# Gate and up of the expert MLP with the expert's weights as stationary operand

## The chip, the cores and the metric

The kernel runs on one core of a Trainium2 chip. The metric is the device time of one execution in microseconds. Two executions of the kernel before took 453.4 and 459.5 us (median 456.45).

## The reference

One transformer layer on 2 x 1024 tokens of width 256, all in float32. First a gated linear attention with eight heads in chunks of 128 tokens, then a mixture of eight experts, on which the change acts:

```python
probs = softmax(x @ router_w.T)
w = _top_p_weights(probs, 0.9)          # weights of the kept experts, 0 for the others
for e in range(8):
    g = silu(x @ gate_w[e].T)           # 256 -> 512
    u = x @ up_w[e].T                   # 256 -> 512
    y = (g * u) @ down_w[e].T           # 512 -> 256
    out = out + y * w[:, e:e + 1]
```

Each token keeps the experts that its probabilities need to pass 0.9, so that the number of tokens of an expert depends on the data.

## The kernel before

**Stages.** The attention runs over eight chunks and writes normalised tokens to DRAM (`token_rows`, 256 values and eight expert weights to a row). Then the router's result is turned into lists: for each expert the tokens that keep it, cut in tiles of 128 (at least five tiles to an expert; a list's unused places point to empty rows). The expert stage goes through all tiles in order. The tile counts lie in registers; each expert has three tiles written out and a loop for the rest, and the experts go in pairs, since weights have two buffers.

**One tile.** GpSimd gathers 128 rows into `xg` (line 271). VectorE copies them to `xcur` (`take`, line 856). TensorE transposes the two halves of 128 columns into PSUM (`turn_x`, line 1183). To multiply float32 values exactly enough, each operand is split in two float32r parts: ScalarE writes the high part (`xhi`, line 487), VectorE the rest (`xlo`, line 861). A product is the sum of three: high by high, high by low, low by high. `products` (line 1159) takes the pairs of `x_parts`: stationary `xhi` or `xlo` (128 x 128, tokens as columns), moving 512 columns of `whi` or `wlo`. Gate is six such matmuls into `pG`, up six into `pU`, with tokens on the output's partitions. ScalarE takes silu of gate (`gact`, line 485), VectorE multiplies it by the token's weight and by up in one instruction (`hid`, line 887). Since down needs the hidden dimension on partitions, TensorE transposes `hid` in four pieces (`turn_h`, line 1190, into `pHT`), and ScalarE and VectorE split it into `hhi` (line 482) and `hlo` (line 875). `down` is twelve matmuls of 256 moving columns into `pY`. ScalarE copies that to `ybuf` (line 500), and GpSimd adds the rows to the output in DRAM by an indirect DMA (`scatter`, line 282).

**Order.** Each engine has its instructions written in order by hand, one tile behind another: TensorE's `pe_tile(i)` does the transposes of the hidden tile i - 1, gate(i), up(i), the transposes of x for i + 1, and down(i - 1). VectorE's `vec_tile(i)` does `hlo` of i - 1, `hid` of i, `xlo` of i + 1, the copy of the next tile's weights (`wcur`, line 863), `take` for i + 2 and the index copy for the gather of i + 4 (`idx_g`, line 829). ScalarE's `act_tile(i)` does `hhi`, `gact`, `xhi`, and at the end `sum_out`, which copies the scatter's indices (`idx_s`, line 497) and evicts `pY`. A scatter waits until the one before it has landed (line 278).

**Work for the next expert.** In the first tiles of an expert ScalarE splits the next expert's raw weights into `whi` (line 316, tiles 0 to 2) and VectorE into `wlo` (line 531, tiles 1 to 3). After the tiles 0 to 3 VectorE also marks the list of the expert after that: `mark_tiles`, `mark_tokens` (line 804) and two of `mark_places` (line 809). In the first tile TensorE builds the next list between gate and up, and VectorE writes it (lines 816 and 819).

Of the kernel before, what the change touches and what calls it, by code (L numbers as in the profile page):

```python
# [5 lines left out]
def gla_moe_layer(nc, x, Wq, Wk, Wkg1, Wkg2, bkg2, Wv, Wg, bg, Wo, rw, gate_w, up_w, down_w, out):  # L6
# [14 lines left out]
    F32 = mybir.dt.float32  # L21
    ALU = mybir.AluOpType
    ACT = mybir.ActivationFunctionType
    AX = mybir.AxisListType
    P = 128
    NB, T, D = 2, 1024, 256
# [4 lines left out]
    KD = D // P  # L31
    R = 16
    E = 8
# [10 lines left out]
    I = 512  # L44
    IC = I // P
    WN = KD * I
    ROW = D + E
    SPLIT = 3
    MINT = SPLIT + 2
    LAG = 4  # L50
# [5 lines left out]
    with ExitStack() as ctx:  # L56
        def sb(name, shape, dt=F32):
            return ctx.enter_context(nc.sbuf_tensor(name, shape, dt))

        def sem(name):  # L60
            return ctx.enter_context(nc.semaphore(name))
# [8 lines left out]
        ident = sb("ident", [P, P]); upto = sb("upto", [P, P])  # L70
# [33 lines left out]
        raw = sb("raw", [P, 3 * WN])  # L104
        whi = [sb(f"whi{q}", [P, 3 * WN], F32R) for q in range(2)]; wlo = [sb(f"wlo{q}", [P, 3 * WN], F32R) for q in range(2)]
        flat = sb("flat", [P, E * NT + NT + 2 * LAG], U32); idx_g = sb("idx_g", [P, 2], U32); idx_s = sb("idx_s", [P, 2], U32)
        xg = sb("xg", [P, 2 * ROW]); xcur = sb("xcur", [P, ROW]); wcur = sb("wcur", [P, E])
        xhi = sb("xhi", [P, KD * P], F32R); xlo = sb("xlo", [P, KD * P], F32R)
        gact = sb("gact", [P, I]); hid = sb("hid", [P, I]); hhi = sb("hhi", [P, I], F32R); hlo = sb("hlo", [P, I], F32R)
        ybuf = sb("ybuf", [P, 2 * D])  # L110
# [3 lines left out]
        pS = ctx.enter_context(nc.psum_tensor("pS", [P, 1024], F32))  # L114
        pX = ctx.enter_context(nc.psum_tensor("pX", [P, 512], F32))
        pQK = ctx.enter_context(nc.psum_tensor("pQK", [P, 512], F32))
        pZ = ctx.enter_context(nc.psum_tensor("pZ", [P, 512], F32))
        pGate = ctx.enter_context(nc.psum_tensor("pGate", [P, 512], F32))
        pVY = ctx.enter_context(nc.psum_tensor("pVY", [P, 512], F32))
# [31 lines left out]

            "whi_d wlo_d "

            "idx_g_d idx_s_d gathered0 gathered1 take_d xT_ps xhi_d xlo_d wcur_d g_ps gact_d u_ps hid_d hidT_ps hhi_d hlo_d y_tile_ps y_tile_d scattered "

            "turn_pool scatter_turn turn_vec turn_act all_done "
        )
        S = {name: sem(name) for name in names.split()}
        block = ctx.enter_context(nc.Block())

        pG = pS[:, 0:I]; pU = pS[:, I:2 * I]; pXT = pX; pHT = pQK; pY = pVY
        pSlot = pO[:, 0:E * (NT + 1)].rearrange("p (c t) -> p c t", c=E); pList = pZ[:, 0:NT]
        scores = pS[:].rearrange("p (u r l i) -> p u r l i", u=2, r=2, l=2)
        pOut = pO[:].rearrange("p (l b i) -> p l b i", l=2, b=NB)
# [134 lines left out]
        def _(e):  # L299
# [177 lines left out]


            def act_tile(i, first, split=None):
                if not first:  # L480
                    e.wait_ge(S["hidT_ps"], i)
                    e.activation(hhi[:], pHT[:], ACT.Copy).then_inc(S["hhi_d"], 1)  # L482
                    e.wait_ge(S["hid_d"], i)
                e.wait_ge(S["g_ps"], i + 1)
                e.activation(gact[:], pG[:], ACT.Silu).then_inc(S["gact_d"], 1)  # L485
                e.wait_ge(S["xT_ps"], i + 2)
                e.activation(xhi[:], pXT[:, 0:KD * P], ACT.Copy).then_inc(S["xhi_d"], 1)  # L487
                if split is not None:
                    split_hi(*split)
                if not first:  # L490
                    sum_out(i)


            def sum_out(i):
                e.wait_ge(S["scatter_turn"], i)
                e.sem_inc(S["turn_act"], 1)
                e.activation(idx_s[:, bass.ds((i + (LAG - 1)) & 1, 1)], flat[:, bass.ds(i + (LAG - 1), 1)], ACT.Copy).then_inc(S["idx_s_d"], 1)  # L497
                e.wait_ge(S["y_tile_ps"], i)
                e.sem_inc(S["turn_act"], 1)
                e.activation(ybuf[:, bass.ds(((i + (LAG - 1)) & 1) * D, D)], pY[:, 0:D], ACT.Copy).then_inc(S["y_tile_d"], 1)  # L500

            def act_pair(pr, first, more):
                for q in range(2):
# [10 lines left out]
                act_pair(pr, False, True)  # L514
            act_pair(E // 2 - 1, False, False)
            n_tiles = e.value_load(starts[0:1, E:E + 1], min_val=MINT * E, max_val=NT * E)
            e.wait_ge(S["hidT_ps"], n_tiles)
            e.activation(hhi[:], pHT[:], ACT.Copy).then_inc(S["hhi_d"], 1)
            sum_out(n_tiles)

            e.wait_ge(S["scatter_turn"], n_tiles + 1)
# [5 lines left out]
        def _(e):  # L527
# [279 lines left out]
            def mark_places(ei, half):  # L807
                t0, n = half * (NT // 2), NT // 2
                e.tensor_tensor(place_hot[:, t0 * P:(t0 + n) * P].rearrange("p (t s) -> p t s", t=n),
                                slot_place[:, bass.ds(ei * NT + t0, n)].unsqueeze(2).broadcast_to([P, n, P]),  # L810
                                iota_b[:].unsqueeze(1).broadcast_to([P, n, P]), ALU.is_equal).then_inc(S["place_hot_d"], 1)
# [23 lines left out]
            src, k, turns = tiles_f[0], 1, 0  # L835
            while k < E:
                dst = tiles_f[(turns + 1) % 2]
# [4 lines left out]
                src, k = dst, 2 * k  # L842
# [16 lines left out]
            def vec_x(i):  # L859
                e.wait_ge(S["xhi_d"], i + 1)  # L860
                e.tensor_tensor(xlo[:], pXT[:, 0:KD * P], xhi[:].bitcast(F32), ALU.subtract).then_inc(S["xlo_d"], 1)  # L861
                e.wait_ge(S["take_d"], i + 3)
                e.tensor_copy(wcur[:], xcur[:, D:ROW]).then_inc(S["wcur_d"], 1)

# [5 lines left out]
                next_gather(i + 2, lists)  # L870


            def vec_ht(i):
                e.wait_ge(S["hhi_d"], i)
                e.tensor_tensor(hlo[:], pHT[:], hhi[:].bitcast(F32), ALU.subtract).then_inc(S["hlo_d"], 1)  # L875

            def vec_tile(ei, i, first, lists, list_at=None, split=None):
                if not first:  # L880
                    vec_ht(i)
                if split is not None:
                    split_lo(*split)
                e.wait_ge(S["wcur_d"], i + 1)
                e.wait_ge(S["gact_d"], i + 1)
                e.wait_ge(S["u_ps"], i + 1)
                e.scalar_tensor_tensor(hid[:], gact[:], wcur[:, bass.ds(ei, 1)], pU[:], ALU.mult, ALU.mult).then_inc(S["hid_d"], 1)  # L887
                e.wait_ge(S["hid_d"], i + 1)
                vec_x(i + 1)
                if list_at is not None:  # L890
                    write_list(ei + 1, list_at)
                vec_take(i + 2, lists)
# [19 lines left out]
            take(0, first=True)  # L912
            next_gather(2, 1)
            vec_x(0)
            mark_places(1, 1)
            vec_take(1, 1)
            vec_pair(0, True, True)
# [1 line left out]
                vec_pair(pr, False, True)  # L919
            vec_pair(E // 2 - 1, False, False)  # L920
            n_tiles = e.value_load(starts[0:1, E:E + 1], min_val=MINT * E, max_val=NT * E)
            vec_ht(n_tiles)

            e.wait_ge(S["take_d"], n_tiles + 4)
            take(n_tiles + 2)
            next_gather(n_tiles + 4, E)
# [2 lines left out]
        def _(e):  # L929
# [12 lines left out]
            for k in range(KD):  # L942
                last = e.matmul(pQK[:, k * HALF:(k + 1) * HALF], wkg1T[:, k * P:(k + 1) * P], wkg2[:], start=True, stop=True)
# [212 lines left out]
            def products(dst, parts, done):  # L1156
                last = None
                for m, (a, w) in enumerate(parts):
                    last = e.matmul(dst, a, w, start=(m == 0), stop=(m == len(parts) - 1))  # L1159
                last.then_inc(S[done], 1)  # L1160


            def x_parts(q, m):
                for k in range(KD):
                    c = slice(k * P, (k + 1) * P)
                    w = slice(m * WN + k * I, m * WN + (k + 1) * I)
                    yield xhi[:, c], whi[q][:, w]
                    yield xhi[:, c], wlo[q][:, w]
                    yield xlo[:, c], whi[q][:, w]

            def h_parts(q):
                for k in range(IC):
# [11 lines left out]
                last.then_inc(S["xT_ps"], 1)  # L1184


            def turn_h(i):
                e.wait_ge(S["hid_d"], i)
                for k in range(IC):
                    last = e.transpose(pHT[:, k * P:(k + 1) * P], hid[:, k * P:(k + 1) * P], ident[:])  # L1190
                last.then_inc(S["hidT_ps"], 1)


            def down(i, q):
                e.wait_ge(S["hlo_d"], i)
                e.wait_ge(S["y_tile_d"], i + 1)
                products(pY[:, 0:D], list(h_parts(q)), "y_tile_ps")


            def pe_tile(i, q, q_before, first, next_list=None):  # L1200
                if not first:
                    turn_h(i)
                e.wait_ge(S["xlo_d"], i + 1)
                if not first:
                    e.wait_ge(S["gact_d"], i)
                products(pG, list(x_parts(q, 0)), "g_ps")
                if next_list is not None:
                    build_list(next_list)
                products(pU, list(x_parts(q, 1)), "u_ps")
                turn_x(i + 1)  # L1210
                if not first:
                    down(i, q_before)
# [16 lines left out]
                pe_pair(pr, False, True)  # L1229
            pe_pair(E // 2 - 1, False, False)  # L1230
            n_tiles = e.value_load(starts[0:1, E:E + 1], min_val=MINT * E, max_val=NT * E)
            turn_h(n_tiles)
            down(n_tiles, 1)


# [31 lines left out]
```

## Time and profile before

| | |
|---|---|
| two executions | 453.4 and 459.5 us, median 456.45 |
| profiled execution | 454.13 us, span 452.4 us |
| TensorE busy (PE), its weight loads (PEld) | 411.2 us (91%), 338.6 us (75%) |
| VectorE, ScalarE, GpSimd busy | 284.7, 210.0, 143.5 us |
| mean granted TensorE clock | 0.967 |
| chain that ended last | PE 41%, DMA 36%, issue 10%, DVE 6% |

The device time is the span and 1.7 us around it. Busy shares are means over the attention (up to about 177 us) and the expert stage. Matmuls overlap in the pipeline, so the time that one costs is read from the starts of consecutive ones, not from its duration. PE is matmuls, PEld the loads of the stationary operand, DVE VectorE, ACT ScalarE, POOL GpSimd. Form `128*128 128x512` in a row means a stationary operand of 128 x 128 and 512 moving columns.

### The profile page before, as it was taken

Reading aid. Unit: us, or ns where it says so; the run is one execution under the profiler, and the core shown is the slowest. Engines: PE = TensorE matmul, PEld = TensorE weight load, DVE = VectorE, ACT = ScalarE, POOL = GpSimd, SP = SyncE. Lnnn points to the kernel's source line nnn. Section 1 sums busy time; section 2 is a strip of 40 time slices with the busy share of each in tenths; the row PEclk is TensorE's granted clock in tenths of the full one; section 3 lists DMA queues with packets and bytes.
Section 4 is the critical chain, followed back from the end, with each engine's and each line's share of the span. In section 5 each row is a group of like instructions: output and inputs, shape, how many; then the busy total and the mean of one; then the engine's idle time right before and its main releaser. Section 6 shows DMA issues by size and latency. Waiting matters only on the chain.

```text
span 452.4 us, 9493 instructions
## 1 busy us (share of the span) xinstructions
PE 411.2 (91%) x2809; PEld 338.6 (75%) x2810; DVE 284.7 (63%) x681; ACT 210.0 (46%) x478; POOL 143.5 (32%) x132
## 2 busy tenths in 40 slices
PE   7999999999997975999999999999999999999920
PEld 6866777777774873788888878877888878888820
DVE  3598778668568566574775855845865846645420
ACT  1667565665763210444644535534535525444410
POOL 3000000000000003154545635635445636455553
PEclk9999999999998798899999999999999999999995
DMA  6600011011001034054362262443262443332430
GB/s 191 242 1 25 25 46 46 0 46 46 23 25 46 25 70 134 25 138 99 60 190 47 43 186 49 110 118 51 56 186 47 102 128 55 53 55 43 64 55 15
DMA packets 29097, 33.59 MB, mean 74 GB/s; under 512 B 5894, under 2 KB 23248, under 8 KB 29072
## 3 DMA queue, kind: packets, MB, share of 16 engines
q0 software_dynamic: 9792, 13.12, 17.0%
q1 hardware_dynamic: 17296, 19.08, 12.6%
q10 hardware_dynamic: 1984, 1.08, 0.9%
q8 instruction: 12, 0.20, 0.2%
q14 instruction: 13, 0.11, 0.1%
HBM read 23.06 MB, written 10.95 MB: 75 GB/s over the span
## 4 chain that ended last, share of the span: by engine, by line
PE 41%; DMA 36%; issue 10%; DVE 6%; ACT 3%; POOLq 2%; POOL 1%; DVEq 0%; ACTq 0%
DMA out_dram<-ybuf,idx_s 32%; PE pS L1159 7%; PE pVY L933 6%; DMA xg<-token_rows,idx_g 3%; PE pS L956 3%; PE pZ L933 3%; PE pGate L933 3%; PE pQK L933 3%; PE pVY L1159 3%; PE pS L938 2%; PE pO L1019 2%; PE pX L1052 2%; PE pO L1002 1%; PE pX L1038 1%; PE pQK L1190 1%
## 5 line engine op out<-in xcount | busy, mean ns | idle before, releaser
L271 POOL DMA_INDIRECT xg<-token_rows,idx_g x54 | 57.9, 1073 | 192.7 <-DVE idx_g L829 178.4
L282 POOL DMA_INDIRECT out_dram<-ybuf,idx_s x50 | 81.2, 1624 | 109.6 <-ACT idx_s L497 54.6
L1159 PE MATMUL pS<-whi,xhi 128*128 128x512 f32 x196 | 83.2, 424 | 1.0 <-DVE xlo L861 1.0
L1159 PE MATMUL pS<-wlo,xhi 128*128 128x512 f32 x196 | 78.3, 400 | 0.0
L1159 PE MATMUL pS<-whi,xlo 128*128 128x512 f32 x196 | 78.3, 400 | 0.0
L1159 PE MATMUL pVY<-whi,hhi 128*128 128x256 f32 x196 | 59.1, 302 | 5.0 <-DVE hlo L875 5.0
L1159 PE MATMUL pVY<-wlo,hhi 128*128 128x256 f32 x196 | 55.2, 282 | 0.0
L1159 PE MATMUL pVY<-whi,hlo 128*128 128x256 f32 x196 | 55.1, 281 | 0.0
L887 DVE SCALAR_TENSOR_TENSOR hid<-gact,wcur,pS 128x512 f32<-128x512 f32 x49 | 36.5, 745 | 23.6 <-PE pS L1159 23.4
L856 DVE COPY xcur<-xg 128x264 f32 (+1 forms) x52 | 16.8, 323 | 49.6 <-DMA xg<-token_rows,idx_g 33.8
L485 ACT ACTIVATE gact<-pS 128x512 f32<-128x512 f32 x49 | 29.3, 598 | 32.5 <-PE pS L1159 32.5
L1159 PEld LDWEIGHTS pS<-whi,xlo 128*128 128x128 f32 x196 | 37.4, 191 | 8.9
L1159 PEld LDWEIGHTS pS<-whi,xhi 128*128 128x128 f32 x196 | 37.4, 191 | 7.9 <-issue 1.3
L875 DVE TENSOR_TENSOR hlo<-pQK,hhi 128x512 fp32r<-128x512 f32 x49 | 33.7, 687 | 14.3 <-ACT hhi L482 12.4
L1159 PEld LDWEIGHTS pS<-wlo,xhi 128*128 128x128 f32 x196 | 37.6, 192 | 6.6
L1159 PEld LDWEIGHTS pVY<-whi,hhi 128*128 128x128 f32 x196 | 36.9, 188 | 7.0 <-DVE hlo L875 4.6
L487 ACT ACTIVATE xhi<-pX 128x256 fp32r<-128x256 f32 x49 | 18.9, 385 | 48.9 <-PE pX L1183 48.8
L1159 PEld LDWEIGHTS pVY<-whi,hlo 128*128 128x128 f32 x196 | 37.0, 189 | 0.0
L1159 PEld LDWEIGHTS pVY<-wlo,hhi 128*128 128x128 f32 x196 | 37.0, 189 | 0.0
L482 ACT ACTIVATE hhi<-pQK 128x512 fp32r<-128x512 f32 x48 | 28.6, 597 | 7.3 <-issue 5.3
L1190 PE MATMUL pQK<-ident,hid 128*128 128x128 f32 x196 | 29.7, 274 | 2.2 <-issue 1.4
L531 DVE TENSOR_TENSOR wlo<-raw,whi 128x1024 fp32r<-128x1024 f32 x24 | 29.2, 1216 | 1.6 <-ACT whi L316 1.6
(169 smaller groups left out, 714.5 us busy)
## 6 DMA issues: line engine op xcount, KB each, us to landing
raw<-in_L_ffn_gate_w_dram SPq DMA_DIRECT2D x8, 512.0 KB, 3.7
raw<-in_L_ffn_up_w_dram SPq DMA_DIRECT2D x8, 512.0 KB, 4.6
raw<-in_L_ffn_down_w_dram SPq DMA_DIRECT2D x8, 512.0 KB, 6.5
out_dram<-x SPq DMA_DIRECT2D x8, 256.0 KB, 2.1
token_rows<-x2n SPq DMA_DIRECT2D x8, 256.0 KB, 2.2
xs<-in_L_attn_x_dram SPq DMA_DIRECT2D x2, 768.0 KB, 7.5
xg<-token_rows,idx_g POOLq DMA_INDIRECT x54
out_dram<-ybuf,idx_s POOLq DMA_INDIRECT x50, 3.8
```

The costliest lines, as they stand in the source:

```text
L271: e.indirect_dma_start(out=xg[:, u * ROW:(u + 1) * ROW], out_offset=None, in_=rows[:, :], in_offset=bass.IndirectOffsetOnAxis(ap=idx_g[:, ...
L282: e.indirect_dma_start(out=sums[:, :], out_offset=bass.IndirectOffsetOnAxis(ap=idx_s[:, u:u + 1], axis=0), in_=ybuf[:, u * D:(u + 1) * D], ...
L482: e.activation(hhi[:], pHT[:], ACT.Copy).then_inc(S["hhi_d"], 1)
L485: e.activation(gact[:], pG[:], ACT.Silu).then_inc(S["gact_d"], 1)
L487: e.activation(xhi[:], pXT[:, 0:KD * P], ACT.Copy).then_inc(S["xhi_d"], 1)
L531: e.tensor_tensor(wlo[q][:, m * WN:(m + 1) * WN], raw[:, m * WN:(m + 1) * WN], whi[q][:, m * WN:(m + 1) * WN].bitcast(F32), ALU.subtract). ...
L856: e.tensor_copy(xcur[:], xg[:, bass.ds((i & 1) * ROW, ROW)]).then_inc(S["take_d"], 1)
L875: e.tensor_tensor(hlo[:], pHT[:], hhi[:].bitcast(F32), ALU.subtract).then_inc(S["hlo_d"], 1)
L887: e.scalar_tensor_tensor(hid[:], gact[:], wcur[:, bass.ds(ei, 1)], pU[:], ALU.mult, ALU.mult).then_inc(S["hid_d"], 1)
L933: last = e.matmul(dst, lhs(k), rhs(k), start=(k == 0), stop=(k == KD - 1))
L1159: last = e.matmul(dst, a, w, start=(m == 0), stop=(m == len(parts) - 1))
L1190: last = e.transpose(pHT[:, k * P:(k + 1) * P], hid[:, k * P:(k + 1) * P], ident[:])
```

## The change

Gate and up swap their operands: a block of 128 x 128 of the expert's weights is stationary, and the 128 tokens of `xhi` or `xlo` move. The output has the hidden dimension on partitions and tokens in the free dimension, 128 columns to a chunk, and `pG` and `pU` hold the four chunks side by side. `hid` comes out as down needs it, so `turn_h` and `pHT` go, and `hhi` and `hlo` are made from `hid` in SBUF. Since tokens no longer lie on the partitions of `hid`, the token's weight is copied to a column of its own (`wtile`) and applied by ScalarE's eviction of `pY`. The order on ScalarE and VectorE changes with it: `hhi` comes after `xhi`, once down of the tile before has finished with `hhi`; `hlo` follows `xlo`; `wtile` waits for the eviction of the tile before, and `wcur`, `take` and the gather's index follow it.

```diff
...
@@ -477,18 +477,23 @@
 
 
             def act_tile(i, first, split=None):
-                if not first:
-                    e.wait_ge(S["hidT_ps"], i)
-                    e.activation(hhi[:], pHT[:], ACT.Copy).then_inc(S["hhi_d"], 1)
-                    e.wait_ge(S["hid_d"], i)
                 e.wait_ge(S["g_ps"], i + 1)
                 e.activation(gact[:], pG[:], ACT.Silu).then_inc(S["gact_d"], 1)
+                e.wait_ge(S["u_ps"], i + 1)
                 e.wait_ge(S["xT_ps"], i + 2)
                 e.activation(xhi[:], pXT[:, 0:KD * P], ACT.Copy).then_inc(S["xhi_d"], 1)
+                take_hid(i + 1, first)
                 if split is not None:
                     split_hi(*split)
                 if not first:
                     sum_out(i)
+
+
+            def take_hid(i, first=False):
+                if not first:
+                    e.wait_ge(S["y_tile_ps"], i - 1)
+                e.wait_ge(S["hid_d"], i)
+                e.activation(hhi[:], hid[:], ACT.Copy).then_inc(S["hhi_d"], 1)
 
 
             def sum_out(i):
@@ -496,8 +501,9 @@
                 e.sem_inc(S["turn_act"], 1)
                 e.activation(idx_s[:, bass.ds((i + (LAG - 1)) & 1, 1)], flat[:, bass.ds(i + (LAG - 1), 1)], ACT.Copy).then_inc(S["idx_s_d"], 1)
                 e.wait_ge(S["y_tile_ps"], i)
+                e.wait_ge(S["wtile_d"], i)
                 e.sem_inc(S["turn_act"], 1)
-                e.activation(ybuf[:, bass.ds(((i + (LAG - 1)) & 1) * D, D)], pY[:, 0:D], ACT.Copy).then_inc(S["y_tile_d"], 1)
+                e.activation(ybuf[:, bass.ds(((i + (LAG - 1)) & 1) * D, D)], pY[:, 0:D], ACT.Copy, scale=wtile[:]).then_inc(S["y_tile_d"], 1)
 
             def act_pair(pr, first, more):
                 for q in range(2):
@@ -514,8 +520,6 @@
                 act_pair(pr, False, True)
             act_pair(E // 2 - 1, False, False)
             n_tiles = e.value_load(starts[0:1, E:E + 1], min_val=MINT * E, max_val=NT * E)
-            e.wait_ge(S["hidT_ps"], n_tiles)
-            e.activation(hhi[:], pHT[:], ACT.Copy).then_inc(S["hhi_d"], 1)
             sum_out(n_tiles)
 
             e.wait_ge(S["scatter_turn"], n_tiles + 1)
@@ -859,6 +863,9 @@
             def vec_x(i):
                 e.wait_ge(S["xhi_d"], i + 1)
                 e.tensor_tensor(xlo[:], pXT[:, 0:KD * P], xhi[:].bitcast(F32), ALU.subtract).then_inc(S["xlo_d"], 1)
+
+
+            def vec_weights(i):
                 e.wait_ge(S["take_d"], i + 3)
                 e.tensor_copy(wcur[:], xcur[:, D:ROW]).then_inc(S["wcur_d"], 1)
 
@@ -870,23 +877,30 @@
                 next_gather(i + 2, lists)
 
 
-            def vec_ht(i):
+            def vec_hid(i):
                 e.wait_ge(S["hhi_d"], i)
-                e.tensor_tensor(hlo[:], pHT[:], hhi[:].bitcast(F32), ALU.subtract).then_inc(S["hlo_d"], 1)
+                e.tensor_tensor(hlo[:], hid[:], hhi[:].bitcast(F32), ALU.subtract).then_inc(S["hlo_d"], 1)
+
+
+            def tile_weight(ei, i):
+                e.wait_ge(S["wcur_d"], i + 1)
+                e.wait_ge(S["y_tile_d"], i + LAG)
+                e.sem_inc(S["turn_vec"], 1)
+                e.tensor_copy(wtile[:], wcur[:, bass.ds(ei, 1)]).then_inc(S["wtile_d"], 1)
+                e.wait_ge(S["wtile_d"], i + 1)
 
 
 
             def vec_tile(ei, i, first, lists, list_at=None, split=None):
-                if not first:
-                    vec_ht(i)
                 if split is not None:
                     split_lo(*split)
-                e.wait_ge(S["wcur_d"], i + 1)
                 e.wait_ge(S["gact_d"], i + 1)
                 e.wait_ge(S["u_ps"], i + 1)
-                e.scalar_tensor_tensor(hid[:], gact[:], wcur[:, bass.ds(ei, 1)], pU[:], ALU.mult, ALU.mult).then_inc(S["hid_d"], 1)
-                e.wait_ge(S["hid_d"], i + 1)
+                e.tensor_tensor(hid[:], gact[:], pU[:], ALU.mult).then_inc(S["hid_d"], 1)
                 vec_x(i + 1)
+                vec_hid(i + 1)
+                tile_weight(ei, i)
+                vec_weights(i + 1)
                 if list_at is not None:
                     write_list(ei + 1, list_at)
                 vec_take(i + 2, lists)
@@ -912,6 +926,7 @@
             take(0, first=True)
             next_gather(2, 1)
             vec_x(0)
+            vec_weights(0)
             mark_places(1, 1)
             vec_take(1, 1)
             vec_pair(0, True, True)
@@ -919,8 +934,6 @@
                 vec_pair(pr, False, True)
             vec_pair(E // 2 - 1, False, False)
             n_tiles = e.value_load(starts[0:1, E:E + 1], min_val=MINT * E, max_val=NT * E)
-            vec_ht(n_tiles)
-
             e.wait_ge(S["take_d"], n_tiles + 4)
             take(n_tiles + 2)
             next_gather(n_tiles + 4, E)
@@ -1160,13 +1173,16 @@
                 last.then_inc(S[done], 1)
 
 
-            def x_parts(q, m):
-                for k in range(KD):
-                    c = slice(k * P, (k + 1) * P)
-                    w = slice(m * WN + k * I, m * WN + (k + 1) * I)
-                    yield xhi[:, c], whi[q][:, w]
-                    yield xhi[:, c], wlo[q][:, w]
-                    yield xlo[:, c], whi[q][:, w]
+            def hidden(dst, q, m, done):
+                for c in range(IC):
+                    for k in range(KD):
+                        x = slice(k * P, (k + 1) * P)
+                        w = slice(m * WN + k * I + c * P, m * WN + k * I + (c + 1) * P)
+                        out_c = dst[:, c * P:(c + 1) * P]
+                        e.matmul(out_c, whi[q][:, w], xhi[:, x], start=(k == 0), stop=False)
+                        e.matmul(out_c, whi[q][:, w], xlo[:, x], start=False, stop=False)
+                        last = e.matmul(out_c, wlo[q][:, w], xhi[:, x], start=False, stop=(k == KD - 1))
+                last.then_inc(S[done], 1)
 
             def h_parts(q):
                 for k in range(IC):
@@ -1184,29 +1200,22 @@
                 last.then_inc(S["xT_ps"], 1)
 
 
-            def turn_h(i):
-                e.wait_ge(S["hid_d"], i)
-                for k in range(IC):
-                    last = e.transpose(pHT[:, k * P:(k + 1) * P], hid[:, k * P:(k + 1) * P], ident[:])
-                last.then_inc(S["hidT_ps"], 1)
-
-
             def down(i, q):
                 e.wait_ge(S["hlo_d"], i)
-                e.wait_ge(S["y_tile_d"], i + 1)
+                e.wait_ge(S["y_tile_d"], i + (LAG - 1))
                 products(pY[:, 0:D], list(h_parts(q)), "y_tile_ps")
 
 
             def pe_tile(i, q, q_before, first, next_list=None):
-                if not first:
-                    turn_h(i)
                 e.wait_ge(S["xlo_d"], i + 1)
                 if not first:
                     e.wait_ge(S["gact_d"], i)
-                products(pG, list(x_parts(q, 0)), "g_ps")
+                hidden(pG, q, 0, "g_ps")
                 if next_list is not None:
                     build_list(next_list)
-                products(pU, list(x_parts(q, 1)), "u_ps")
+                if not first:
+                    e.wait_ge(S["hid_d"], i)
+                hidden(pU, q, 1, "u_ps")
                 turn_x(i + 1)
                 if not first:
                     down(i, q_before)
@@ -1229,7 +1238,6 @@
                 pe_pair(pr, False, True)
             pe_pair(E // 2 - 1, False, False)
             n_tiles = e.value_load(starts[0:1, E:E + 1], min_val=MINT * E, max_val=NT * E)
-            turn_h(n_tiles)
             down(n_tiles, 1)
```

## Rows read from the trace of the kernel before

**Rows 1.** Window of the expert stage: PE, PEld, DVE, ACT, POOL busy, granted clock, DMA.
```profile
184.00:430.70 246.70, 241.37 (x1541) 208.34 (x1540) 157.55 (x350) 116.57 (x261) 125.15 (x93) 1.00 0.40 87
```

**Rows 2.** TensorE's timeline over one expert tile: start, duration, engine, line, operation.
```profile
391.06 0.60 PE L1190 MATMUL pQK<-ident,hid 128*128 128x128 f32 x4
391.42 0.48 PE L1159 MATMUL pS<-whi,xhi 128*128 128x512 f32 x1
...
394.30 0.38 PE L1183 MATMUL pX<-ident,xcur 128*128 128x128 f32 x2
...
394.64 0.28 PE L1159 MATMUL pVY<-wlo,hhi 128*128 128x256 f32 x1
...
395.82 0.28 PE L1159 MATMUL pVY<-whi,hlo 128*128 128x256 f32 x1
395.94 0.60 PE L1190 MATMUL pQK<-ident,hid 128*128 128x128 f32 x4
```

**Rows 3.** Groups by line, engine and operation: count, busy time, mean ns, idle before.
```profile
L887 DVE SCALAR_TENSOR_TENSOR hid<-gact,wcur,pS 128x512 f32<-128x512 f32 x49 | 36.5, 745 | 23.6 <-PE pS L1159 23.4
L1159 PEld LDWEIGHTS pS<-wlo,xhi 128*128 128x128 f32 x196 | 37.6, 192 | 6.6
```

**Rows 4.** The chain that ended last, one of its last steps: start, duration, what.
```profile
430.85 3.84 DMA out_dram<-ybuf,idx_s
```

**Rows 5.** GpSimd's timeline at the end, two scatters, idle before each.
```profile
435.69 1.59 POOL L282 DMA_INDIRECT out_dram<-ybuf,idx_s  x1 [1.96 <-ACT idx_s L497]
...
440.52 1.59 POOL L282 DMA_INDIRECT out_dram<-ybuf,idx_s  x1 [1.95 <-ACT idx_s L523]
```

**Rows 6.** Timeline of TensorE's weight loads in three places.
```profile
302.90 0.19 PEld L1159 LDWEIGHTS pS<-whi,xhi 128*128 128x128 f32 x1
303.01 0.19 PEld L1159 LDWEIGHTS pS<-wlo,xhi 128*128 128x128 f32 x1
...
160.21 0.97 PEld L933 LDWEIGHTS pZ<-rw_sb,x2nT 128*128 128x128 f32 x8 [0.92 <-ACT x2nT L412]
...
148.37 1.62 PEld L933 LDWEIGHTS pZ<-rw_sb,x2nT 128*128 128x128 f32 x7 [0.52 <-issue]
```

**Rows 7.** VectorE's timeline in the tile of Rows 2.
```profile
394.61 0.75 DVE L887 SCALAR_TENSOR_TENSOR hid<-gact,wcur,pS 128x512 f32<-128x512 f32 x1 [0.78 <-PE pS L1159]
395.48 0.42 DVE L861 TENSOR_TENSOR xlo<-pX,xhi 128x256 fp32r<-128x256 f32 x1
```

**Rows 8.** TensorE's longest wait in the expert stage: total, times, longest.
```profile
PE pVY L1159 <- DVE hlo L875: 5.0, 7, 2.2
```

**Rows 9.** ScalarE's timeline in a tile that splits weights.
```profile
224.02 1.05 ACT L316 ACTIVATE whi<-raw 128x1024 fp32r<-128x1024 f32 x1
...
225.32 0.38 ACT L500 ACTIVATE ybuf<-pVY 128x256 f32 x1 [0.15 <-PE pVY L1159]
225.60 0.59 ACT L482 ACTIVATE hhi<-pQK 128x512 fp32r<-128x512 f32 x1
```

**Rows 10.** VectorE's timeline between two tiles that split weights.
```profile
224.99 0.16 DVE L863 COPY wcur<-xcur 128x8 f32<-128x8 f32 x1
...
226.13 0.15 DVE L829 COPY idx_g<-flat  x1
226.21 1.22 DVE L809 TENSOR_TENSOR place_hot<-slot_place,iota_b 128x1024 f16<-128x1024 f16 x1
...
227.94 1.21 DVE L531 TENSOR_TENSOR wlo<-raw,whi 128x1024 fp32r<-128x1024 f32 x1
```

**Rows 11.** Groups of the list work on VectorE, 180 to 440 us.
```profile
L804 DVE TENSOR_TENSOR tile_ids<-tile_hot,tok_id 128x256 f16<-128x256 f32 x6 | 2.5, 422 | 0.0
...
L819 DVE SCALAR_TENSOR_TENSOR flat<-pZ,empty 128x16 f32 x7 | 1.2, 176 | 1.8 <-DVE empty L816 1.8
```

**Rows 12.** A group of plain float32 matmuls, 0 to 177 us.
```profile
L933 PE MATMUL pQK<-xnT,wq 128*128 128x256 f32 x32 | 8.2, 379 | 0.0
```

**Rows 13.** Windows ahead of the expert stage where the granted clock fell.
```profile
139.60:146.30 6.70, 3.94 (x52) 2.44 (x48) 6.07 (x17) 3.39 (x10) 0.00 (x0) 1.00 0.23 78
146.40:153.10 6.70, 6.57 (x25) 5.56 (x26) 4.19 (x7) 1.32 (x2) 0.00 (x0) 0.50 0.00 0
```

More of the change, by code:

```diff
@@ L106, in gla_moe_layer @@
         flat = sb("flat", [P, E * NT + NT + 2 * LAG], U32); idx_g = sb("idx_g", [P, 2], U32); idx_s = sb("idx_s", [P, 2], U32)
-        xg = sb("xg", [P, 2 * ROW]); xcur = sb("xcur", [P, ROW]); wcur = sb("wcur", [P, E])
+        xg = sb("xg", [P, 2 * ROW]); xcur = sb("xcur", [P, ROW]); wcur = sb("wcur", [P, E]); wtile = sb("wtile", [P, 1])
         xhi = sb("xhi", [P, KD * P], F32R); xlo = sb("xlo", [P, KD * P], F32R)
@@ L152, in gla_moe_layer @@
             "whi_d wlo_d "
-            "idx_g_d idx_s_d gathered0 gathered1 take_d xT_ps xhi_d xlo_d wcur_d g_ps gact_d u_ps hid_d hidT_ps hhi_d hlo_d y_tile_ps y_tile_d scattered "
+            "idx_g_d idx_s_d gathered0 gathered1 take_d xT_ps xhi_d xlo_d wcur_d wtile_d g_ps gact_d u_ps hid_d hhi_d hlo_d y_tile_ps y_tile_d scattered "
             "turn_pool scatter_turn turn_vec turn_act all_done "
@@ L159, in gla_moe_layer @@
         block = ctx.enter_context(nc.Block())
-        pG = pS[:, 0:I]; pU = pS[:, I:2 * I]; pXT = pX; pHT = pQK; pY = pVY
+        pG = pS[:, 0:I]; pU = pS[:, I:2 * I]; pXT = pX; pY = pVY
         pSlot = pO[:, 0:E * (NT + 1)].rearrange("p (c t) -> p c t", c=E); pList = pZ[:, 0:NT]
```

## The prediction

> **What bounds the kernel now.** I read the windows first, to find the stage that the change touches. The attention runs up to about 177 us and stays as it is. From 184 to 430.7 us TensorE is busy 241 of 246.7 us at a granted clock of 1.00, while VectorE, ScalarE and GpSimd are busy 158, 117 and 125 us [rows 1]. Busy time of overlapping matmuls proves little, so the timeline of one tile comes next [rows 2]. It has no gap: four transposes from 391.06 to 391.42, twelve matmuls of 512 columns from there to 394.30 (2.88 us), two transposes of x, twelve matmuls of 256 columns to 395.94. A tile takes 4.88 us, and there are 49 of them (the count of `hid`) [rows 3]. So TensorE sets the pace.
>
> The chain of waits names something else: for its last part it runs along scatters, one to a tile [rows 4]. A scatter waits for the landing of the one before, 3.84 us, with about 1.0 us of steps around it: at the end, where no matmul is left to hold them, two scatters start 4.83 us apart [rows 5]. So two loops of nearly one length stand side by side. A change that shortens TensorE's tile gains almost nothing; one that lengthens it pays in full.
>
> **The change, part by part.** *Gate and up.* Twelve matmuls of 512 columns become 48 of 128 columns, each with a load of 128 x 128 float32r weights: the trace loads weights for every matmul, also for `wlo`, whose stationary `xhi` has just served `whi` (196 loads of their own) [rows 3]. No float32r matmul here has fewer than 256 moving columns, so the price is bounded. Below: two float32r loads with no long matmul between them start at 302.90 and 303.01 [rows 6], 0.11 us by rows that round to 0.01, so 0.105 at least, if nothing hides. Above, if the form of instruction stays: the 256-column pitch, (395.82 - 394.64) / 10 = 0.118 us [rows 2]. Nearest is the router: full float32 loads of 128 columns with 8 moving ones, where the load alone can set the pitch, (0.97 - 0.19) / 7 = 0.111 us [rows 6]. I take 0.111. 48 x 0.111 = 5.33 against 2.88 us: +2.45 us a tile.
>
> *Transposes.* The four of `hid` go, -0.36 us (391.06 to 391.42) [rows 2]. The period becomes 4.88 + 2.45 - 0.36 = 6.97 us, and 49 x 2.09 = **+102.4 us**. A pitch of 0.105 makes that 14 less, 0.118 16 more.
>
> *Waits of TensorE.* Gate(i + 1) now starts right behind down, where `turn_h` stood, at 395.94 [rows 2]. In that tile `xlo` ends at 395.48 + 0.42 = 395.90 [rows 7]: just in time, with `turn_h` no longer as cover. I cost it at nothing in an ordinary tile, but any delay of `hid` now delays gate by as much. Down's wait for `hlo` gets a whole gate and up as cover; of its 5.0 us, 2.8 lie ahead of the last tile [rows 8]: -2.8.
>
> *The new chain on ScalarE and VectorE.* `tile_weight` waits for the eviction, and behind it on VectorE stand `wcur`, `take`, the gather's index, marks, and the next tile's `split_lo` and `hid`. Counted from `hid`'s start: down ends at 395.82 + 0.28 - 394.61 = 1.49 [rows 2, 7]. `hhi` follows, 0.59 and 0.12 of handing over (as from `hid`'s end, 395.36, to `xlo`), to 2.2 [rows 7, 9]; in a splitting tile `whi`, `idx_s` and `ybuf`, from 224.02 to 225.32 + 0.38, 1.68 us, to 3.9 [rows 9]; `wtile`, an estimate of 0.5 from `wcur`'s 0.16 and three handing-overs, to 4.4; `wcur` to the end of the index, 224.99 to 226.28, 1.29, to 5.7; `wlo`, 1.21 less the 0.08 by which such ops overlap, to 6.8 [rows 10]. A period of 6.97 just covers that. Marks do not fit: `mark_places` adds 1.14 [rows 10], so tile 3's `hid` is 1.0 late. The list, which I put at 0.65 by its second instruction (0.18, and 0.26 of wait for the first), and a `mark_tiles` like `mark_tokens`' 0.42 [rows 11] make tile 1's some 0.85 late; tile 2 is covered by tile 1's delay. Six experts pay 1.85, the seventh, without marks, about 0.5: **+12 us**. Bounds: nothing, if handing over is quicker than I read it, and +25, if tile 2 pays too. Gathers don't suffer: an index written late leaves more than a tile of 6.97 us until `take` needs its rows, and the loop of scatters on GpSimd's queue now has 2 us to spare.
>
> By the Trainium skill (ScalarE: Activation LUTs, "What ACT_TABLE_LOAD costs") a per-partition operand costs an activation some 93 ns more, which would put 0.1 us on `ybuf` and about 1 us on the sum; no row here has that form.
>
> *The end.* The last down waits 2.2 us for `hlo` now [rows 8]; without transposes it waits for `hhi` and an `hlo` like `hid`'s 0.75 behind down, about 1.5: -0.7. And scatters lag by a tile in the kernel before: the one at 435.69 still serves the last tile but one, the last useful one starts 4.83 later [rows 5]. With slack in the loop that lag is gone: -4.8.
>
> *Sum.* 454.1 (the profiled execution, 2.3 under the median) + 102.4 - 2.8 + 12 - 0.7 - 4.8 = 560.2. I predict **560 us**. The bounds of the pitch (-14, +16) and of the late `hid`s (-12, +13) give 534 to 589 for this case.
>
> **A rule of the notes against the rows.** By the Trainium skill (TensorE: Matmul & The Clock Gate, "Back-to-back issue gap") a stream of loads and matmuls of 128 columns keeps 81 ns a pair, which would make the first term +32 instead of +102. The same rule has 131 ns for 512 columns, where this trace has 2.88 / 12 = 0.24 us [rows 2]; it disagrees with the rule for this type.
>
> **Rivals.**
> 1. *Loads hide in part.* If the next load runs further ahead than at the router, the pitch lies between half of 0.118 and 0.111, say 0.084: gate and up 4.03, period 5.67, +39. VectorE's chain of 6.8 us is then late in every splitting tile, some 4.4 us an expert, +29. Total 454 + 39 + 29 - 10 = 512. The rule above would land near here. Against it: the two loads of rows 6 that had no long matmul to wait for. 5%.
> 2. *Not slower: loads hide wholly.* A pitch of 0.059, half of the 256-column one, gives 2.8 us for gate and up, a TensorE tile of 4.4 and, with the scatters' 4.85, about 452 us. It decides below a pitch of about 0.075, where 49 tiles cost less than 2% beyond the 8 us that the end and the waits give back. Against it stand the router's loads, and VectorE's chain, which a period of 4.85 would not cover. 2%.
> 3. *The narrow form runs as plain float32.* Plain matmuls stand twice in the trace (`wq`: two matmuls a chunk in the code, eight chunks, 32 instructions) [rows 12]. If 128 columns are too few for the single pass, 48 matmuls become 96 at 0.111: 10.7 us, period 12.3, +364, about 820. For it: no row has float32r this narrow. Against: nothing in the rows ties the form to a width. 9%.
> 4. *The clock falls.* It stood at 0.50 (1.2 GHz) from 146.4 to 153.1, behind a stretch in which TensorE was busy 3.94 of 6.70 us [rows 13]. There the router's loads are (1.62 - 0.33) / 6 = 0.215 us apart, with 0.33 for the last one's length, an estimate between 0.19 and twice that [rows 6]: gate and up 10.3, down at least 12 x 0.215 = 2.6, a tile of some 13.3 us. The whole stage at that level would give 870, an eighth of it 600. Against: TensorE doesn't stop in the new order. 5%.
>
> **The numbers.** Forecast 79%; its own range is 534 to 589. I widen to **530 to 600**, which takes in the beginnings of rivals 1 and 4 and holds about 80%. About 2% is what a measurement of this kernel tells from no change. Faster by that: 0.5%, part of rival 2; within: 2%, its rest and some of rival 1; slower: 97.5%.
>
> **What would show it.** Starts of matmuls in gate 0.111 us apart, with the loads at the same pitch; 48 such loads a tile and no transposes of `hid`; from one transpose of x to the next 6.97 us in plain tiles, and about 1 us more behind an expert's tiles 1 and 3, put down to `xlo`; scatters that wait for `ybuf` and not for a landing; the last useful scatter right behind the last eviction. It is wrong if the pitch is not the loads' (0.06, 0.08 or 0.22), if the granted clock leaves 1.00 after the first tile, or if VectorE sets the period in plain tiles.

## The result, and the profile after

The changed kernel took 558.9 and 560.3 us (median 559.62) against 453.4 and 459.5: 1.225 times the time before, with an interval of 1.209 to 1.240. Its profiled execution took 558.91 us with a span of 557.1.

The windows first (core 0: stretch, its length, busy time and count of PE, PEld, DVE, ACT, POOL, granted clock, DMA share, GB/s):

```profile
0.00:177.00 177.00, 161.58 (x1225) 124.26 (x1226) 123.05 (x320) 90.70 (x210) 7.18 (x30) 0.97 0.19 62
...
177.50:204.80 27.30, 25.28 (x131) 24.52 (x131) 7.18 (x18) 3.83 (x7) 3.37 (x3) 0.50 0.08 21
204.80:240.00 35.20, 35.20 (x329) 35.20 (x328) 16.83 (x40) 12.24 (x27) 14.17 (x10) 1.00 0.36 83
```

The attention is as it was. The expert stage starts with 27 us at half the granted clock. Behind that, in the window up to 240 us, TensorE and its loads are busy without a gap, where before the loads were busy 208 of 247 us [rows 1]. The timeline of TensorE over one plain tile (start, duration, engine, line, operation) stands beside [rows 2]:

```profile
481.08 0.41 PE L1199 MATMUL pX<-ident,xcur 128*128 128x128 f32 x2
481.24 0.36 PE L1172 MATMUL pVY<-whi,hhi 128*128 128x256 f32 x1
...
482.62 0.28 PE L1172 MATMUL pVY<-whi,hlo 128*128 128x256 f32 x1
482.74 0.23 PE L1182 MATMUL pS<-xhi,whi 128*128 128x128 f32 x1
482.80 0.28 PE L1183 MATMUL pS<-xlo,whi 128*128 128x128 f32 x1
...
487.94 0.28 PE L1184 MATMUL pS<-xhi,wlo 128*128 128x128 f32 x1
488.05 0.41 PE L1199 MATMUL pX<-ident,xcur 128*128 128x128 f32 x2
```

Gate and up take 482.74 to 488.05, 5.31 us for 48 matmuls (2.88 for twelve before), and the tile 488.05 - 481.08 = 6.97 us. The weight loads in it, from the timeline of PEld, start 0.11 us apart:

```profile
483.97 0.19 PEld L1182 LDWEIGHTS pS<-xhi,whi 128*128 128x128 f32 x1
484.08 0.19 PEld L1183 LDWEIGHTS pS<-xlo,whi 128*128 128x128 f32 x1
484.19 0.19 PEld L1184 LDWEIGHTS pS<-xhi,wlo 128*128 128x128 f32 x1
```

Groups by line (count, busy, mean ns, idle before): 784 loads of each kind, 16 a tile, also for the second matmul with the same `whi`; and the scatters, which now wait for evictions.

```profile
L1182 PEld LDWEIGHTS pS<-xhi,whi 128*128 128x128 f32 x784 | 154.8, 197 | 5.8 <-DVE xlo L865 3.8
...
L1183 PEld LDWEIGHTS pS<-xlo,whi 128*128 128x128 f32 x784 | 154.9, 198 | 0.0
L282 POOL DMA_INDIRECT out_dram<-ybuf,idx_s x50 | 81.5, 1631 | 200.0 <-ACT ybuf L506 184.4
```

The chain of waits, which ran 36% over DMA before, is TensorE's:

```profile
PE 80%; DVE 7%; issue 5%; ACT 3%; DMA 2%; DVEq 1%; POOLq 0%; POOL 0%; ACTq 0%
```

### The profile page after: what moved, and what is told of

It reads as the page before. It is cut to its first block, busy times and chain, and to the rows that moved or that the text cites. A ratio compares the mean times of both kernels' runs of the same rounds, so it can differ in the third digit from the quotient of the medians.

```text
span 557.1 us, 12719 instructions
## 1 busy us (share of the span) xinstructions
PE 521.3 (94%) x4377; PEld 480.9 (86%) x4378; DVE 289.5 (52%) x730; ACT 212.7 (38%) x478; POOL 148.2 (27%) x132
## 4 chain that ended last, share of the span: by engine, by line
PE 80%; DVE 7%; issue 5%; ACT 3%; DMA 2%; DVEq 1%; POOLq 0%; POOL 0%; ACTq 0%
PE pS L1182 15%; PE pS L1183 14%; PE pS L1184 14%; PE pVY L1172 11%; PE pVY L946 5%; PE pS L969 3%; PE pZ L946 3%; PE pQK L946 3%; PE pGate L946 2%; PE pX L1199 2%; PE pS L951 2%; PE pO L1032 2%; PE pX L1065 1%; DMA out_dram<-ybuf,idx_s 1%; PE pO L1015 1%
## 5 line engine op out<-in xcount | busy, mean ns | idle before, releaser
L1182 PE MATMUL pS<-xhi,whi 128*128 128x128 f32 x784 | 219.3, 280 | 3.0 <-DVE xlo L865 2.4
L1183 PE MATMUL pS<-xlo,whi 128*128 128x128 f32 x784 | 220.2, 281 | 0.0
L1184 PE MATMUL pS<-xhi,wlo 128*128 128x128 f32 x784 | 220.1, 281 | 0.0
L1182 PEld LDWEIGHTS pS<-xhi,whi 128*128 128x128 f32 x784 | 154.8, 197 | 5.8 <-DVE xlo L865 3.8
L1184 PEld LDWEIGHTS pS<-xhi,wlo 128*128 128x128 f32 x784 | 155.0, 198 | 0.0
L1183 PEld LDWEIGHTS pS<-xlo,whi 128*128 128x128 f32 x784 | 154.9, 198 | 0.0
L899 DVE TENSOR_TENSOR hid<-gact,pS 128x512 f32<-128x512 f32 x49 | 33.6, 685 | 87.8 <-PE pS L1184 87.7
L882 DVE TENSOR_TENSOR hlo<-hid,hhi 128x512 fp32r<-128x512 f32 x49 | 33.9, 692 | 53.6 <-ACT hhi L496 53.5
L496 ACT ACTIVATE hhi<-hid 128x512 fp32r<-128x512 f32 x49 | 30.9, 631 | 49.0 <-PE pVY L1172 49.0
L951 PE MATMUL pS<-head_block,ident 128*128 128x128 f32 x170 | 25.2, 313 | 3.1 <-POOL head_block L237 3.1
```

The costliest lines, as they stand in the source:

```text
L496: e.activation(hhi[:], hid[:], ACT.Copy).then_inc(S["hhi_d"], 1)
L882: e.tensor_tensor(hlo[:], hid[:], hhi[:].bitcast(F32), ALU.subtract).then_inc(S["hlo_d"], 1)
L899: e.tensor_tensor(hid[:], gact[:], pU[:], ALU.mult).then_inc(S["hid_d"], 1)
L951: e.matmul((pS if bank is None else bank)[:, 0:P], ident[:], head_block[:], start=True, stop=True)
L1182: e.matmul(out_c, whi[q][:, w], xhi[:, x], start=(k == 0), stop=False)
L1183: e.matmul(out_c, whi[q][:, w], xlo[:, x], start=False, stop=False)
```

## The experiments

The times before in these runs had medians of 456.0 (first four kernels) and 457.3 us (last four).

**1. Half of the moving columns.** Is it the load or the streaming of columns that sets the pitch? Each matmul of gate and up gets 64 tokens (half of each tile's tokens is left out).

```diff
-                        x = slice(k * P, (k + 1) * P)
+                        x = slice(k * P, k * P + P // 2)
...
-                        out_c = dst[:, c * P:(c + 1) * P]
+                        out_c = dst[:, c * P:c * P + P // 2]
```

> The changed kernel with 64 moving columns instead of 128 in each of the 48 gate and up matmuls (half of each tile's tokens is left out). Theory (the weight load sets the pitch): starts stay 0.11 us apart, the plain tile stays at 6.9 to 7.0 us and the time at about 559. Rival (the moving columns set it): pitch near 0.06, TensorE's tile near 4.5 us, the time bounded by VectorE's chain or the scatters, 470 to 500.

Measured: 730.1 us, one execution. Loads of this kernel in two stretches (timeline of PEld), and its windows:

```profile
206.27 0.19 PEld L1184 LDWEIGHTS pS<-xhi,wlo 128*128 128x128 f32 x1
206.38 0.19 PEld L1182 LDWEIGHTS pS<-xhi,whi 128*128 128x128 f32 x1
...
329.77 0.33 PEld L1183 LDWEIGHTS pS<-xlo,whi 128*128 128x128 f32 x1
329.99 0.33 PEld L1184 LDWEIGHTS pS<-xhi,wlo 128*128 128x128 f32 x1
...
310.00:350.00 40.00, 40.00 (x205) 40.00 (x204) 11.06 (x26) 9.04 (x18) 7.93 (x7) 0.50 0.11 19
450.00:500.00 50.00, 50.00 (x324) 50.00 (x323) 19.73 (x44) 13.18 (x28) 14.79 (x10) 0.67 0.22 53
```

At the full clock the pitch is 0.11 us with half of the columns, so columns don't set it: that part of the theory holds. The time does not come out: I had expected 559. With half of the columns the granted clock leaves 1.00 again and again through the stage, though TensorE is busy without a pause, and at 0.50 the loads are 0.22 us apart. Neither theory had that.

**2. Half of the stationary columns.** The load is halved, the moving columns stay at 128 (half of the hidden values is left out).

```diff
-                        w = slice(m * WN + k * I + c * P, m * WN + k * I + (c + 1) * P)
+                        w = slice(m * WN + k * I + c * P, m * WN + k * I + c * P + P // 2)
-                        out_c = dst[:, c * P:(c + 1) * P]
+                        out_c = dst[0:P // 2, c * P:(c + 1) * P]
```

> The changed kernel with 64 stationary columns instead of 128 in gate and up (half of the hidden values is left out), 128 moving columns as before. Theory (the load sets the pitch and grows with its columns): pitch between 0.055 (half of 0.111) and 0.060 (half of the 256-column pitch), TensorE's tile 4.3 to 4.6, and then VectorE's chain or the scatters set the time: 470 to 500. Rival (pitch is a fixed cost of narrow matmuls): 0.11 and about 559.

Measured: 472.3 us, one execution. Its granted clock is 0.50 from 177.2 to 184.0 us and 1.00 from there to the stage's end: unlike with full loads it came back ahead of the first down. The loads, and what waits for what from 184 to 450 us (total, times, longest):

```profile
300.02 0.14 PEld L1183 LDWEIGHTS pS<-xlo,whi 128*64 128x64 f32 x1
300.08 0.14 PEld L1184 LDWEIGHTS pS<-xhi,wlo 128*64 128x64 f32 x1
...
POOL out_dram L282 <- ACT ybuf L506: 45.6, 19, 3.3
...
ACT hhi L496 <- DVE hid L899: 34.4, 21, 2.4
...
PEld pS L1182 <- DVE xlo L865: 29.1, 29, 1.9
```

The pitch is 0.06 us: it halves with the load's columns, so it is no fixed cost of narrow matmuls. Whether at 0.06 the load or the 128 moving columns set it is not shown, as half of the 256-column pitch is 0.059 [rows 2]. And even then the kernel is slower than before: TensorE's tile of some 4.5 us isn't reached in splitting tiles, since VectorE's `hid` is late there and `xlo` with it, as the second rival's last sentence had it. In this order of work on VectorE, with one column for the token weight, swapped operands would not have won with loads at half their price.

**3. Two columns for the token weight.** `tile_weight` then waits for the eviction of two tiles before. (`wtile` gets its second column, and the eviction reads the column that belongs to its tile.)

```diff
-                e.wait_ge(S["y_tile_d"], i + LAG)
+                e.wait_ge(S["y_tile_d"], i + (LAG - 1))
...
-                e.tensor_copy(wtile[:], wcur[:, bass.ds(ei, 1)])
+                e.tensor_copy(wtile[:, bass.ds(i & 1, 1)], wcur[:, bass.ds(ei, 1)])
```

> The changed kernel with two columns for the token weight, so that VectorE's copy of it waits for the eviction of two tiles before and not of the last one. Theory (the late hid behind the marks comes from this wait): hid starts 0.28 us behind the transposes of x in every tile, intervals of 7.1 to 7.5 us without a list go to 6.95, and the time falls by 3 to 4 us, to about 556. Rival (the marks and the split alone make it late): intervals stay and the time is the changed kernel's, 559 to 560.

Measured: 555.6 us (555.1 to 556.9), 1.219 (1.217 to 1.222) times before. VectorE's timeline behind the same tile of an expert, first of the changed kernel, then of this one:

```profile
342.44 0.15 DVE L889 COPY wtile<-wcur 128x1 f32 x1 [0.83 <-ACT ybuf L506]
...
343.78 0.15 DVE L833 COPY idx_g<-flat  x1
343.90 1.22 DVE L813 TENSOR_TENSOR place_hot<-slot_place,iota_b 128x1024 f16<-128x1024 f16 x1
345.05 1.29 DVE L535 TENSOR_TENSOR wlo<-raw,whi 128x1024 fp32r<-128x1024 f32 x1
346.26 0.68 DVE L899 TENSOR_TENSOR hid<-gact,pS 128x512 f32<-128x512 f32 x1
```

```profile
339.60 0.15 DVE L889 COPY wtile<-wcur  x1
...
342.28 1.22 DVE L535 TENSOR_TENSOR wlo<-raw,whi 128x1024 fp32r<-128x1024 f32 x1
343.71 0.69 DVE L899 TENSOR_TENSOR hid<-gact,pS 128x512 f32<-128x512 f32 x1 [0.22 <-PE pS L1184]
```

With one column the weight's copy stands 0.83 us for the eviction, and `hid` starts straight behind `wlo`: late. With two, VectorE waits 0.22 us for TensorE: in time. The last 46 intervals between transposes of x sum to 326.6 us with one column (210.11 to 536.71) and to 323.4 with two. The late `hid`s cost 3.2 us.

**4. Dense matmuls ahead of the first tile.** 17 more plain matmuls in TensorE's pause before the stage.

```diff
             build_list(0)
-            keep_clock(9)
+            keep_clock(26)
```

> The changed kernel with 17 more dense float32 matmuls (34 passes of 0.11 us) in TensorE's pause ahead of the first tile. Theory (the granted clock fell in that pause and stayed at 0.50 over two and a half tiles, which cost about 9 us): the clock stays at 1.00, the first three intervals fall from 12.5, 11.9 and 8.3 to about 9.5, 6.9 and 7.0, and the time to about 550. Rival (matmuls paced by loads lower the clock themselves): it falls to 0.50 again a few us into the first tile, and the time stays at 559 or more.

Measured: 551.6 to 563.5 us (median 558.5). The windows of the profiled execution:

```profile
176.00:181.80 5.80, 4.78 (x44) 4.57 (x42) 3.12 (x8) 0.38 (x1) 2.59 (x2) 1.00 0.25 70
181.80:215.90 34.10, 33.11 (x170) 32.71 (x170) 9.25 (x22) 6.46 (x12) 5.30 (x4) 0.50 0.08 16
215.90:300.00 84.10, 84.00 (x768) 83.49 (x767) 41.65 (x100) 30.09 (x65) 34.96 (x24) 1.00 0.31 72
```

In this execution the theory fell and the rival's mechanism holds: the clock was up when the first tile began and fell with narrow matmuls running, behind one wait of 1.02 us (for `xlo`, ahead of gate at 179.76). The first down, from 200.95, did not bring it back; it rose at 215.9. This is the longest of four executions, 563.5 us at a mean granted clock of 0.951; the others had 0.960 (558.4 and 558.7) and 0.971 (551.6). If the clock outside the stage was alike, those means put 24, 24 and 11 us of the stage at 0.50, an estimate. So in one of the four the fall was much shorter than the 27 us without the added matmuls, and none is shown to be without it.

**5. Fewer matmuls in the kernel before.** Does TensorE alone set the pace there? One of the three parts of gate and up is left out.

```diff
-                    yield xlo[:, c], whi[q][:, w]
```

> The kernel before with one of the three parts of gate and up left out (low part of x by high part of the weights): eight matmuls of 512 columns a tile instead of twelve, TensorE's tile 3.95 us instead of 4.88. Theory (the scatters' loop of 4.85 us stands right behind TensorE): the median interval stays at 4.8 to 4.9 and the time at 448 to 456. Rival (TensorE alone sets the pace): 0.93 x 49 = 46 us less, about 410.

Measured: 453.6 us, one execution, beside 457.3 (452.7 to 462.6); the median interval from one transpose of x to the next is 4.92. The chain of waits runs on scatters (start, duration, what), as in [rows 4]:

```profile
386.47 3.88 DMA out_dram<-ybuf,idx_s
390.59 0.56 issue
391.37 3.90 DMA out_dram<-ybuf,idx_s
```

So 46 us of work taken from TensorE are worth some 4 here, which is within the spread of the kernel before: the two loops of the prediction do stand side by side.

**6. The token weight alone, in the kernel before.** `hid` without it, two weight columns, the eviction scales.

```diff
-                e.scalar_tensor_tensor(hid[:], gact[:], wcur[:, bass.ds(ei, 1)], pU[:], ALU.mult, ALU.mult)
+                e.tensor_tensor(hid[:], gact[:], pU[:], ALU.mult)
...
-                e.activation(ybuf[:, ...], pY[:, 0:D], ACT.Copy)
+                e.activation(ybuf[:, ...], pY[:, 0:D], ACT.Copy, scale=wtile[:, bass.ds((i + 1) & 1, 1)])
```

> The kernel before with only the token weight moved: hid without it, two columns for the weight, ScalarE scales at the eviction; matmuls, transposes and order else as before. Theory (the moved weight is no part of the 103 us): within 1% of the kernel before, 454 to 460, the eviction some 0.1 us longer. Rival (VectorE's one more copy makes hid late in tiles that split and mark): up to 0.4 us in four tiles of seven experts, 460 to 468.

Measured: 458.3 us, 1.006 times before (1.001 to 1.010). This part of the change costs about 2 us (0.5 to 4.5) in the old order, inside the expected 1%. The eviction, first of the kernel before, then of this one:

```profile
L500 ACT ACTIVATE ybuf<-pVY 128x256 f32 x47 | 18.1, 385 | 17.2 <-PE pVY L1159 17.2
...
L501 ACT ACTIVATE ybuf<-pVY,wtile 128x256 f32 (+1 forms) x49 | 23.2, 474 | 31.4 <-PE pVY L1173 28.4 <-DVE wtile L874 1.4 <-issue 0.5
```

**7. The same dense matmuls in the kernel before**, with the edit of experiment 4.

> The kernel before with 17 more dense float32 matmuls ahead of the first expert tile. Theory (matmuls of 512 columns keep the granted clock up once it is up): no stretch at 0.50 in the first tile, the first interval falls from 7.25 to about 5, the time by 2 us, to about 454. Rival (the first tile's clock falls anyway, as in the changed kernel): no change, 456.

Measured: 456.6 us, 1.000 (0.996 to 1.004). In the profiled execution, at 462.3 us the longest of twelve, the expert stage has no stretch at 0.50 and the first interval is 4.78 us, as expected. There the first tile began at 181.5 instead of 177.0 us. The added matmuls are not the cause of that: the list's matmul, which runs ahead of them, already starts at 175.24 and not at 170.90, in an execution whose granted clock was down for longer in the attention. From it to the first transposes it is 6.29 us with them and 6.05 without, so they cost some 0.2. Why the median gains nothing from the shorter first interval stays open. No version here that computes the whole layer beats the kernel before.

**8. Dense matmuls among the narrow ones**, with two weight columns and the edit of experiment 4.

```diff
                 if next_list is not None:
                     build_list(next_list)
+                if first:
+                    keep_clock(8, pQK)
...
                 turn_x(i + 1)
+                if first:
+                    keep_clock(8, pQK)
```

> The changed kernel with two weight columns, 17 more dense matmuls ahead of the first tile, and eight dense ones each between gate and up of the first tile and behind its up (32 passes, 3.5 us). Theory (the clock falls where narrow matmuls stand without wide ones among them, as ahead of the first down): no stretch at 0.50 in the expert stage, first three intervals about 11, 7 and 7, 547 to 551. Rival (dense ones in between don't hold it): 0.50 over the first tiles again, 556 to 560.

Measured: 550.2 us (549.2 to 550.5), 5.4 less than experiment 3. The windows:

```profile
176.00:181.70 5.70, 4.68 (x42) 4.47 (x42) 3.05 (x8) 0.38 (x1) 2.56 (x2) 1.00 0.26 71
181.70:188.50 6.80, 6.80 (x48) 6.80 (x47) 0.00 (x0) 0.60 (x1) 0.94 (x1) 0.50 0.08 21
188.50:300.00 111.50, 111.50 (x1018) 111.41 (x1019) 57.00 (x136) 40.62 (x86) 40.90 (x29) 1.00 0.30 67
```

The clock falls once more in the first gate, against the theory, but with the dense matmuls it is back within 7 us, where it took 27 and 34 in the profiled executions without them. The other three executions have mean granted clocks of 0.972 to 0.974, as this one. The first three intervals are 12.1, 7.3 and 6.9 us.

## Why the prediction was right, and where it was wrong

The time came out at 559.6 against 560. The main term is right; four smaller ones are not, and they cancel. The spans differ by 557.1 - 452.4 = 104.7 us. The first transposes of x are the marks (TensorE's timeline before and after, first tiles and, after, the last):

```profile
176.95 0.50 PE L1183 MATMUL pX<-ident,xcur 128*128 128x128 f32 x2 [3.39 <-DVE xcur L856]
...
193.56 0.38 PE L1183 MATMUL pX<-ident,xcur 128*128 128x128 f32 x2
```

```profile
177.41 0.63 PE L1199 MATMUL pX<-ident,xcur 128*128 128x128 f32 x2 [3.41 <-DVE xcur L860]
189.87 0.65 PE L1199 MATMUL pX<-ident,xcur 128*128 128x128 f32 x2
201.81 0.65 PE L1199 MATMUL pX<-ident,xcur 128*128 128x128 f32 x2
210.11 0.41 PE L1199 MATMUL pX<-ident,xcur 128*128 128x128 f32 x2
...
536.71 0.41 PE L1199 MATMUL pX<-ident,xcur 128*128 128x128 f32 x2
```

The window of the kernel before ahead of [rows 1], with its granted clock of 0.51:

```profile
177.00:184.00 7.00, 5.97 (x30) 4.29 (x31) 1.90 (x5) 0.98 (x2) 1.89 (x2) 0.51 0.23 61
```

- **Gate, up and the transposes** (+102.4 forecast): right. Pitch 5.31 / 48 = 0.111 us, plain tile 6.97 us. The router's loads were the right row, and experiments 1 and 2 show that it is the load. Rival 3 is out, one matmul to a load, and so is rival 1. The 81 ns a pair of the Trainium skill (TensorE: Matmul & The Clock Gate, "Back-to-back issue gap") don't hold for this type: the trace has 111, and the measurement decides.
- **The clock** (rival 4, 5%, not in the sum): it happened, at the stage's start. The first three intervals took 32.7 us (16.6 before), where 3 x 2.09 more were forecast: 9.8 us more than that. In both kernels it fell behind the pause of 3.4 us that the rows above show ahead of the first transposes. Before, it was back at 184.0; now it stayed down to 204.8, in the third interval. The prediction had named a clock off 1.00 after the first tile as a sign of being wrong, and this sign came. "TensorE doesn't stop" was no argument against it: in experiment 4 it fell with a wait of 1.02 us ahead, and experiment 7 has that wait too, with matmuls of 512 columns behind it, and no fall. Until the first down, gate and up stand alone; here the clock rose 2.7 us after the first down had begun (202.11) and stayed at 1.00 for the rest of the stage. That the wide matmuls of down bring it back is argued: in experiment 4 the first down did not. The fall cost less than the rival's 40 because two tiles ran at 0.50 and not six, and part of the first had done so before as well.
- **Late `hid`s** (+12 forecast, 0 to 25): the place is right, the size is not: 3.2 (experiment 3). The index was copied 343.93 - 338.68 = 5.25 us behind `hid`'s start, where I had 5.7: the eviction ended 3.60 behind it and not 3.9, and for `wtile` I put 0.5, where it starts 0.16 behind the eviction's end and takes 0.15. So the next `hid` came 0.6 late and not 1.0. And gate, which I gave no cover, has some 0.2: `xlo` starts 0.64 behind `hid`'s start and not 0.87 [rows 7], and that interval is 7.37 us, 0.4 longer than a plain one.
- **TensorE's waits** (-2.8 forecast): the other 46 intervals rose by 326.6 - 235.5 = 91.1 us. 46 x 2.08 (median interval, 6.97 against 4.89) and the 3.2 make 98.9, so 7.8 us of waits went, and not 2.8. I had counted the one wait that the view names. The rest lies in longer intervals around the changes of expert, up to 6.7 us before. Two landings of scatters, of 6.2 and 7.1 us, in the chain of waits before would explain part of them, since the scatters now have 2 us to spare; that is argued and not tested.
- **The end** (-5.5 forecast): 20.4 us behind the last transposes of x against 23.4, so -3.0. The wait for `hlo` fell by the forecast 0.7, from 2.2 to 1.5. The lag of scatters shrank and did not go: from the end of the last eviction to the start of the last useful scatter it is 2.99 us, where it was 4.79 (440.52 - 435.73). The last two evictions end at 539.65 and 542.39, closer than a landing, and the last useful scatter still waits for the one before.

```profile
540.55 1.59 POOL L282 DMA_INDIRECT out_dram<-ybuf,idx_s  x1 [4.08 <-ACT idx_s L502]
...
545.38 1.59 POOL L282 DMA_INDIRECT out_dram<-ybuf,idx_s  x1 [1.95 <-ACT idx_s L527]
```

Against the forecast, clock and end cost 9.8 and 2.5 more, late `hid`s and waits 8.8 and 5.0 less. That the sum ends within 2 us is luck in these four; the range of 534 to 589 is what its terms could bear.

By the Trainium skill (ScalarE: Activation LUTs, "What ACT_TABLE_LOAD costs") a per-partition operand costs some 93 ns: experiment 6 has 474 against 385 ns for the same eviction, and the trace agrees. The prediction saw no row of that form, but the trace before has one with a column as bias: over 128x256 values out of PSUM, `z_log<-pZ,bias_k` took 476 ns (line 373) and `k_end<-pQK`, without a column, 377 (line 343).

## What to carry to other kernels

Before swapping a matmul's operands, count the weight loads and ask which one of load and moving columns sets the pitch: with 512 columns the load was hidden, with 128 it was the whole price, and four transposes saved 0.36 us where 36 more pairs cost 2.43. The price of a form that a trace lacks can be read from a distant row that isolates the same resource, as the router's eight-column matmuls did. A wait that a change puts into an engine's order is to be followed to the next tile's first instruction; here a second buffer of one column took it away.

## What the runs showed of the hardware

- A load of 128 float32r columns takes 0.111 us at the full clock (experiment 1) and 0.21 at half of it (the first tiles of the changed kernel), one of 64 columns at most 0.06 (experiment 2). With the narrow matmuls a fall of the clock doubles the cost of gate and up.
- A TensorE that is busy by the profile can lose its clock: 64-column matmuls behind full loads did so throughout the stage (mean 0.67 in one stretch, 0.50 for 40 us in another), 128-column ones did so once, in the first tile (experiments 4 and 8, behind a wait of 1.02 us), 512-column ones in the same place and behind the same wait not (one execution, experiment 7). Where it was down already as the 128-column ones began, it stayed down for 27 us (the changed kernel).
- Times of one kernel spread by how long the clock is down: experiment 4 has 551.6 us at a mean clock of 0.971 and 563.5 at 0.951; experiment 8, where it is back early, 549.2 to 550.5.
